# A neighbour sum with the gathered rows as weights and the one-hot as the moving operand

## The edit

The product of an edge tile is split into four of 128 columns, in which the gathered rows are the weights and the one-hot moves; the bank and `acc` then hold each node tile's sums turned (feature by node, four blocks of 128). `phase_sage` multiplies these with `W_l` directly. The scaling by one over the degree moves into the addition of `own`. The scaled copy, its transposes and the copy out of PSUM are gone, the steps are one shorter, and the products with `W_l` have four banks.

```diff
@@ phase_mean, TensorE
-                tens.matmul(psA[n % MB][:], oh[:, n % MO, :], G[:, n % MR, :], start=True, stop=True).then_inc(summed, 1)
+                for kt in range(KT):
+                    cols = slice(kt * P, (kt + 1) * P)
+                    ins = tens.matmul(psA[n % MB][:, cols], G[:, n % MR, cols], oh[:, n % MO, :], start=True, stop=True)
+                ins.then_inc(summed, 1)
@@ phase_sage
+    SH = 4
...
-            n0 = max(n0, e0 + 3)
+            n0 = max(n0, e0 + 2)
...
-        psT = [p.ps(f"psT{u}", [P, D]) for u in range(2)]
-        psH = [p.ps(f"psH{u}", [P, D]) for u in range(2)]
+        psH = [p.ps(f"psH{u}", [P, D]) for u in range(SH)]
@@ SyncE
-                m = n - 4
+                m = n - 3
@@ ScalarE
-                u = n % 2
-                if n < NT:
-                    c.wait_ge(turned, n + 1)
-                    wait(c, prod, n - 1)
-                    nc.scalar.activation(xT[:, u], psT[u][:].rearrange("p (k t) -> p k t", k=KT),
-                                         ACT.Copy).then_inc(cop, 1)
-                m = n - 2
+                m = n - 1
...
-                    if n == e + 2:
+                    if n == e + 1:
@@ TensorE
                 if n < NT:
-                    t.wait_ge(md, n + 1)
-                    wait(t, cop, n - 1)
+                    wait(t, hs, n - SH + 1)
                     for kt in range(KT):
-                        ins = tens.transpose(psT[u][:, kt * P:(kt + 1) * P], ag[:, u, kt * P:(kt + 1) * P], K.ident[:])
-                    ins.then_inc(turned, 1)
-                m = n - 1
-                if 0 <= m < NT:
-                    t.wait_ge(cop, m + 1)
-                    wait(t, hs, m - 1)
-                    for kt in range(KT):
-                        ins = tens.matmul(psH[m % 2][:], xT[:, m % 2, kt, :], w[:, kt, :],
+                        ins = tens.matmul(psH[n % SH][:], acc[:, n, kt * P:(kt + 1) * P], w[:, kt, :],
                                           start=(kt == 0), stop=(kt == KT - 1))
                     ins.then_inc(prod, 1)
@@ VectorE
-                u = n % 2
-                if n < NT:
-                    wait(v, turned, n - 1)
-                    vv.tensor_scalar(ag[:, u, :], acc[:, n, 0:D], K.rdeg[:, n, :], None, ALU.mult).then_inc(md, 1)
-                m = n - 2
+                m = n - 1
                 if 0 <= m < NT:
                     v.wait_ge(prod, m + 1)
                     wait(v, sgd, m - 1)
-                    vv.tensor_tensor(h[:, m % 2, :], psH[m % 2][:], own[:, m, :], ALU.add).then_inc(hs, 1)
+                    vv.scalar_tensor_tensor(h[:, m % 2, :], psH[m % SH][:], K.rdeg[:, m, :], own[:, m, :], ALU.mult,
+                                            ALU.add).then_inc(hs, 1)
...
-                    if n == e + 3:
+                    if n == e + 2:
...
-                m = n - 3
+                m = n - 2
```

More of the change, by code:

```diff
@@ L1850, in phase_sage @@
         xt = p.sb("xt", [P, XB, D])
-        ag = p.sb("ag", [P, 2, D])
-        xT = p.sb("xT", [P, 2, KT, P])
         h = p.sb("h", [P, 2, D])
@@ L1871, in phase_sage @@
         xl = [p.sem(f"xl{q}") for q in range(XB)]
-        md = p.sem("md")
-        turned = p.sem("turned")
-        cop = p.sem("cop")
         prod = p.sem("prod")
```

## The computation

```python
def _L1_gnn_ref(x, edge_index, W_l, W_r, b):
    src = edge_index[0]
    dst = edge_index[1]
    n = x.shape[0]
    msg = x[src]
    agg = jax.ops.segment_sum(msg, dst, num_segments=n)
    deg = jax.ops.segment_sum(jnp.ones((src.shape[0],), x.dtype), dst, num_segments=n)
    mean = agg / jnp.maximum(deg, 1.0)[:, None]
    h = mean @ W_l + b + x @ W_r
    return h * jax.nn.sigmoid(h)
...
x = x + _L1_gnn_ref(_layernorm(x, axis=-1), edge_index, L1_gnn_W_l, L1_gnn_W_r, L1_gnn_b)
x = x + _L1_ffn_ref(_layernorm(x, axis=-1)[None], ...)[0]
```

## The kernel as it stood

| | |
|---|---|
| time, median of 3 runs | 2432.34 us (2432.03 to 2433.61) |
| span of the profiled execution | 2427.9 us |
| TensorE (PE) busy | 2033.5 us, 84% |
| VectorE (DVE) busy | 1467.7 us, 60% |
| ScalarE (ACT) busy | 919.9 us, 38% |
| GpSimd (POOL) busy | 1037.0 us, 43% |
| the sum's products (L1186) | 1041.7 to 1557.5 us |
| the products with `W_l` (L1985) | 1562.7 to 1683.0 us |

### One profiled run, no edit

The page is one execution under the profiler, slowest core; times in us unless marked ns, Lnnn a source line. Parts: engine busy times, 40 slices in busy tenths (PEclk is TensorE's granted clock), DMA queues, the critical chain, the costliest instruction groups (busy, mean ns, idle before and its releaser), DMA issues. The chain is left out here.

```text
span 2427.9 us, 33639 instructions
## 1 busy us (share of the span) xinstructions
PE 2033.5 (84%) x8826; PEld 1296.0 (53%) x8826; DVE 1467.7 (60%) x3150; ACT 919.9 (38%) x2800; POOL 1037.0 (43%) x1073
## 2 busy tenths in 40 slices
PE   5957888888885726089999998998999999999998
PEld 4735666666664224033333333455445888888534
DVE  6647999999998661565555555587763222222343
ACT  2324565566663503455555555444101111111000
POOL 1147777777752305177777777400001111111331
PEclk9978999999997858589999999998899999999999
DMA  4558888888863535777777777775314999999652
GB/s 142 127 175 241 248 248 248 245 248 248 248 189 114 213 103 114 242 241 224 223 224 224 223 224 238 237 269 186 119 63 163 367 365 366 366 365 362 235 192 88
DMA packets 278021, 543.48 MB, mean 224 GB/s; under 512 B 44001, under 2 KB 122049, under 8 KB 277677
## 3 DMA queue, kind: packets, MB, share of 16 engines
q0 software_dynamic: 82592, 268.48, 37.9%
q1 hardware_dynamic: 177219, 240.65, 29.2%
q10 hardware_dynamic: 18058, 32.64, 3.9%
HBM read 455.87 MB, written 86.57 MB: 223 GB/s over the span
## 5 line engine op out<-in xcount | busy, mean ns | idle before, releaser
L895 PE MATMUL g_psA<-g_G,g_oh 128*128 128x261 f32 x1760 | 447.5, 401 | 88.8 <-DVE acc L1062 69.8
L832 POOL DMA_INDIRECT g_G<-tab,src_of_item x440 | 430.6, 979 | 171.8 <-issue 104.5
L1186 PE MATMUL g_psA<-g_G,g_oh 128*128 128x512 f32 x832 | 395.9, 610 | 96.7 <-DMA g_G<-tab,src_of_tile 64.8
L1139 POOL DMA_INDIRECT g_G<-tab,src_of_tile x416 | 393.5, 946 | 171.0 <-issue 78.9
L1225 DVE TENSOR_TENSOR acc<-acc,g_psA 128x512 f32 x416 | 285.6, 687 | 214.1 <-PE g_psA L1186 175.2
L895 PEld LDWEIGHTS g_psA<-g_G,g_oh 128*128 128x128 f32 x1760 | 328.4, 195 | 157.0 <-issue 91.9
L953 ACT ACTIVATE g_G<-g_G 128x64 f32<-128x64 f32 x1320 | 320.2, 335 | 0.0
L1186 PEld LDWEIGHTS g_psA<-g_G,g_oh 128*128 128x128 f32 x832 | 147.1, 191 | 323.3 <-issue 203.7
L2360 PE MATMUL mo_bank<-mo_xT,mo_w 128*128 128x128 f32 x2304 | 269.1, 275 | 0.2 <-ACT mo_xT L2397 0.2
L2360 PEld LDWEIGHTS mo_bank<-mo_xT,mo_w 128*128 128x128 f32 x2304 | 263.0, 192 | 1.0 <-ACT mo_xT L2397 0.5
L2263 POOL DMA_INDIRECT mo_g<-tab,mo_slot x72 | 68.0, 945 | 457.1 <-PE mo_bank L2350 325.1
(11 more groups left out here) (420 smaller groups left out, 2554.7 us busy)
## 6 DMA issues: line engine op xcount, KB each, us to landing
mo_w<-in_L_ffn_w SPq DMA_DIRECT2D x216, 512.0 KB, 8.0
ys<-mo_y ACTq DMA_DIRECT2D x72, 256.0 KB, 5.7
g_ot<-reld SPq DMA_DIRECT2D x26, 512.0 KB, 6.1
ys<-sg_zeros SPq DMA_DIRECT2D x24, 512.0 KB, 3.9
g_G<-tab,src_of_item POOLq DMA_INDIRECT x440
g_pen<-pend SPq DMA_DIRECT2D x208, 32.0 KB
g_G<-tab,src_of_tile POOLq DMA_INDIRECT x416, 3.7
tab<-fi_row SPq DMA_DIRECT2D x25, 261.0 KB, 2.6
```

What stands on the lines that cost most here:

```text
L832: q.indirect_dma_start(G[:, j % RING, :], None, tab0, bass.IndirectOffsetOnAxis(K.src[:, j:j + 1], 0)).then_inc(gs[g % 3], 16)
L895: ins = tens.matmul(psA[u][:, f, 0:HW], oh[:, n % OR, h, :], G[:, r + h, f * HW:(f + 1) * HW], start=(h == 0), stop=(h == SUP - 1))
L1139: g.indirect_dma_start(G[:, n % MR, :], None, table, bass.IndirectOffsetOnAxis(K.src1[:, n:n + 1], 0)).then_inc(got[n % MR], 16)
L1186: tens.matmul(psA[n % MB][:], oh[:, n % MO, :], G[:, n % MR, :], start=True, stop=True).then_inc(summed, 1)
```

## On the chip

Run time went down by 0.71%.

The changed kernel took 2413.86 us (median of 5 runs, 2410.94 to 2423.89) against 2432.34 us; the ratio is 0.9929, 95% interval 0.9904 to 0.9954, so it is 11 to 23 us faster. Its profiled execution spans 2409.7 us against 2427.9 us.

What follows compares the result with a forecast made beforehand. The gather was taken to bound the aggregation and TensorE the next stage. Gains of 11 + 2 + 1.5 = 14.5 us, less about half a microsecond for the aggregation, gave 2418 us, between 2409 and 2428.

Steps and rivals of the forecast that it cites:

- the 14.5 us of the sum: Stage behind the aggregation: predicted gain, 11 us for transposes, 2 at the start and 1.5 for waits inside.
- The transposes, 25 x 0.45 = 11 us: Next stage, bound by TensorE: removing the transposes saves 0.45 us in each of 25 steps, 11 us.
- The waits inside the stage, 1 to 2 us: Next stage: TensorE's waits for the scaling may go, giving 1 to 2 us.
- The start, about 2 us beyond the transposes: Start of next stage: scaling, transposing and copying hold the first product; about 2 us more go beyond the transposes.
- Scaling and copying are free: Next stage: TensorE is the bound, VectorE busy 103.91 of 142 us; scaling folded into VectorE's add costs nothing new.
- The aggregation within 3 us: Aggregation: the gather keeps the pace at 1.25 us a tile, so the stage stays within 3 us.
- both levels (1.16 and 1.20): Aggregation: TensorE's time per tile, 1.16 us before and about 1.20 us after, under the gather's 1.25.
- The way to slower, 0.15 us for a short record: Aggregation: records cost 0.15 us instead of 0.117, adding some 87 us, near 2505 us; slower by over 0.2%: 0.07.
- The tail, taken as unchanged: Next stage: VectorE's tail of norm, gate and top two stays; no gain or loss was counted.

## Afterwards

### Why the prediction was right

It forecast 2418 us, from a gain of 14.5 us in the stage behind the aggregation less half a microsecond in the aggregation, with a range of 2409 to 2428; 2413.86 was measured, with an interval of 11 to 23 us for the gain. The main cause is what it named: TensorE bounded the stage behind the aggregation, and 25 times four transposes left it. Put back alone, with nobody waiting for them, they cost 8.5 us beside kernels timed with them (2421.42 against 2412.97 and 2412.85 us; 11 us by the ratios to the kernel before), and 9.6 us in the stretch of the products with `W_l`. That the stage gave just the 14.5 us of the sum is in part luck: the start and the products gave 2.8 + 13.0 = 15.8 us, and 1.3 us went back in a tail that scatters by more than that.

**The transposes, 25 x 0.45 = 11 us: right.** The price was read as the distance from the transposes' start to the next product's start (0.45 us), not from their busy time (0.60 us, which overlaps the product). In the run with the transposes put back the same distance is 0.44 us.

**The waits inside the stage, 1 to 2 us: slightly short.** The products shrank by 120.3 - 107.3 = 13.0 us. Before, TensorE was busy 118.04 us of its 120.3, so 2.3 us were waits, and 10.7 us are left for the 23 sets of transposes that stood in this stretch (23 x 0.45 = 10.4).

**The start, about 2 us beyond the transposes: right.** From the stage's first instruction to its first product 3.12 us became 0.36, which is 2.8 us less, of which two sets of transposes (2 x 0.44) were in the 11 us already; 1.9 us are left.

**Scaling and copying are free: right.** With a scaled copy on VectorE and a copy on ScalarE put back into each step, the kernel took 2412.85 us and the products still 107.3 us. VectorE was busy 91.87 us of these, so it had room, though less than the stage's average before suggested. Folding the scaling into the addition made that instruction 745 ns long instead of 690, 25 x 0.055 = 1.4 us in all; TensorE was busy for all of the products' 107.3 us and so didn't wait for it there.

**The aggregation within 3 us: right, by a smaller margin than it looks.** With the aggregation alone changed the kernel took 2430.00 us, ratio 1.0004 (0.9992 to 1.0016). With the gathers left out, TensorE needs 1.095 us a tile in the old form and 1.131 in the new one, and these 0.036 us more are what the forecast had (0.04). The forecast of both levels (1.16 and 1.20) was 6% high. It divided the busy time, and a 512-column record counts as busy for 0.59 us although the next can start 0.43 us behind it: the difference counts wherever a wait follows, which is the likely reason. The gather, one each 1.25 us, hides all of it. Had it not, 15.1 us would have been lost here, and all of the gain with it: without gathers the changed kernel took 2368.01 us and the old one 2364.97 us.

**The way to slower, 0.15 us for a short record: it didn't happen.** It would have made 8 x 0.15 us of products plus the rest, 1.46 us a tile. Measured without gathers, the whole tile took 1.131 us. The weight load of a 128x128 block lasts 190 ns in the trace, yet it stays behind the records, which follow each other at about 0.11 us.

**The tail, taken as unchanged: right within its scatter.** The last gates behind the last product took 27.0 us against 25.7. In both kernels TensorE waits 2.7 us for the norm there, and the granted clock goes from 1.00 to 0.50, the lower of its levels (1.2 instead of 2.4 GHz); a gate then takes 2.45 us instead of 1.29. That the idle time does it is shown by the run with 52 unread transposes in these waits: the clock stayed at 1.00, the tail took 19.8 us and the kernel 2406.85 us. This agrees with the Trainium skill, page "TensorE: Matmul & The Clock Gate", section "What's actually happening", by which the lower rate is the default and activity releases it. When the clock goes down and when it comes back differs between profiles of the same tail. In the kernel before it was back in time for the last gates (16 records in 2.02 us), in the changed one not until the tail was over (3.52 us for the same), which covers the 1.3 us; with the old step order and two banks it was back still earlier, and the tail took 23.3 us. The change in the next stage didn't bring this about: nine profiles with the same tail lie between 23.3 and 27.1 us.

**What stays open.** Of the 18.2 us between the two profiled spans, 14.5 belong to the stage, 2.1 lie ahead of the aggregation and 1.6 behind the last gate, in code that wasn't touched. The first gather of the aggregation started between 1025.9 and 1035.5 us over all profiles, whose code up to there is the same, so 2.1 us is well within that scatter. No run isolates the 1.6 us. Nor does one put the waiting between the three engines back without the transposes: with the transposes back the stage was still 4.3 us shorter than before (144.8 against 149.1 us), and that this is the start and the waits inside is read from the traces and not tested alone.

### What to carry to other kernels

A product's operands can change places for little where the moving side was 512 columns wide (1.131 instead of 1.095 us a tile here), and for nothing where another engine keeps the pace; other widths weren't measured. If the consumer wants the result turned, its transposes, its copies and the waits between three engines go. Price a removed instruction by the distance between the starts around it, and test who keeps the pace by taking the suspected pacer away: here the aggregation had 1.25 us of gather over 1.13 us of TensorE, and with a faster gather the change would have been worth next to nothing. Where a matrix stage ends in a chain of short waits, look at the granted clock there and try filling the waits with unread transposes, which here gave 6 us of 2413.

### What the runs showed of the hardware

- A float32 product of 128 columns with weights of its own costs a quarter of a 512-column one plus 4%: 470.6 against 455.5 us for 416 tiles with everything else equal, 0.036 us on 0.86 (two records, 0.43 us from start to start), although weight loads rise from 206 to 423 us of busy time.
- Behind 107 us in which TensorE was busy throughout, a single wait of 2.72 us was enough in the changed kernel: the transposes behind it ran at half the clock (1.11 us for four instead of 0.60), and so did the rest of the tail, 22 us. In the run with the old step order and two banks the clock fell about a microsecond behind that wait and was back 14 us later. With the waits filled by transposes that nobody reads it stayed at 1.00, and the tail took 19.8 us instead of 23.3 to 27.1.
- An indirect gather of 128 rows of 2 KB occupies GpSimd 0.95 us and is followed by 0.30 us in which the next is not begun, also where it waits for nothing: 1.25 us a gather, 519 us for 416 of them in both kernels, and 23.9 us from the first to the last of the 20 where only these are issued.
